# Dense attention of a graph network: one raise of the levels a step, 32 steps ahead, and shifts of rank 3

**Profiler page.** How to read it: one execution, slowest core, us unless ns; L and a number is a source line. 1 busy time by engine, 2 the same in 40 slices (tenths; PEclk the granted TensorE clock), 3 DMA queues, 4 the chain that set the end, 5 groups by cost and what they waited for, 6 DMA issues and landing times. The chain is left out here.

```text
span 4182.2 us, 43021 instructions
## 1 busy us (share of the span) xinstructions
PE 2873.2 (69%) x11840; PEld 1393.6 (33%) x11843; DVE 2392.9 (57%) x3860; ACT 1842.0 (44%) x2482; POOL 880.5 (21%) x953
## 2 busy tenths in 40 slices
PE   5777667633333333334898998888868988899885
PEld 3333557333333333333322222222253222222221
DVE  6889653111111111112678778888648888877886
ACT  2666413200000000000477667777716777767774
POOL 0000000277777777774000000000000000000000
PEclk9988789755555555555589889999958999978997
DMA  1333200611111111111003012030300030301200
GB/s 40 111 108 111 58 2 0 256 25 24 24 24 24 24 24 24 24 24 26 12 8 104 4 31 81 4 104 5 101 1 16 4 104 8 104 4 34 63 1 17
DMA packets 158766, 184.33 MB, mean 44 GB/s; under 512 B 30658, under 2 KB 111618, under 8 KB 158596
## 3 DMA queue, kind: packets, MB, share of 16 engines
q1 hardware_dynamic: 131980, 154.98, 12.6%
q0 software_dynamic: 26624, 27.32, 3.5%
HBM read 125.58 MB, written 56.64 MB: 44 GB/s over the span
## 5 line engine op out<-in xcount | busy, mean ns | idle before, releaser
L1418 PE MATMUL psum<-counts 128*65 128x270 f32 (+1 forms) x3200 | 1354.7, 549 | 114.6 <-DVE counts L1622 57.5
L1622 DVE SCALAR_TENSOR_TENSOR counts<-counts 128x782 f32<-128x782 f32 x800 | 773.0, 969 | 345.1 <-ACT counts L1503 344.8
L1186 PE MATMUL psum<-counts 128*128 128x64 f32 x1664 | 408.3, 427 | 730.6 <-DMA counts<-relation_table,counts 728.8
L1072 POOL DMA_INDIRECT counts<-relation_table,counts x832 | 839.5, 1009 | 285.8 <-issue 244.2
L1503 ACT ACTIVATE counts<-psum 128x782 f32<-128x782 f32 x800 | 655.6, 819 | 409.4 <-PE psum L1407 357.0
L1589 DVE SCALAR_TENSOR_TENSOR counts<-counts,a_level 128x782 f32<-128x782 f32 x768 | 789.1, 1027 | 21.7 <-DVE counts L1589 1.4
L1496 ACT ACTIVATE psum<-counts,a_src 128x782 f32<-128x782 f32 x800 | 732.3, 915 | 26.2 <-ACT counts L1503 0.4
L1108 DVE TENSOR_TENSOR counts<-iota,item_lists 128x512 f32<-128x512 f32 x208 | 143.9, 693 | 1028.9 <-PE psum L1186 1023.6
L1418 PEld LDWEIGHTS psum<-counts 128*65 128x65 f32 x3200 | 402.7, 146 | 944.8 <-issue 732.8
L1186 PEld LDWEIGHTS psum<-counts 128*128 128x128 f32 x1664 | 370.3, 327 | 769.3 <-issue 769.3
L733 ACT ACTIVATE stat<-stat,eps 128x25 f32<-128x25 f32 (+1 forms) x6 | 1.9, 317 | 1252.0 <-DVE stat L723 1252.0
(11 more groups left out here) (289 smaller groups left out, 1669.6 us busy)
## 6 DMA issues: line engine op xcount, KB each, us to landing
counts<-counts_table SPq DMA_DIRECT2D x200, 391.0 KB, 3.8
counts_table<-count_staging SPq DMA_DIRECT2D x25, 1600.0 KB, 7.1
counts<-relation_table,counts POOLq DMA_INDIRECT x832, 2.5
relation_table<-r_made SPq DMA_DIRECT2D x25, 512.0 KB, 2.6
counts<-a_dst_rows SPq DMA_DIRECT2D x32, 391.0 KB, 3.5
stored_lists<-counts SPq DMA_DIRECT2D x1, 832.0 KB
item_lists<-stored_lists SPq DMA_DIRECT2D x1, 832.0 KB
x_nodes<-in_x SPq DMA_DIRECT2D x1, 800.0 KB, 4.7
```

The source lines that it names most:

```text
L1072: nc.gpsimd.indirect_dma_start(out=rows[:, slot, u, :], out_offset=None, in_=table, in_offset=bass.IndirectOffsetOnAxis(ap=staged[:, half, ...
L1186: nc.tensor.matmul(core.psum[:, bass.ds(blocks[u] * D, D)], hots[:, slot, u, :], rows[:, slot, u, :], start=False, stop=True, skip_group_c ...
L1418: last = nc.tensor.matmul(sums_psum[:, lo:hi], att.values[:, j, u % HEADS, :], att.expd[:, n % WEIGHT_RING, lo:hi], start=(j == 0), stop=( ...
L1622: nc.vector.scalar_tensor_tensor(expd, expd, HUGE, att.slices[:, g % SLICE_RING, :], ALU.min, ALU.mult).then_inc(weighted, 1)
```

**Starting point.**

| what | before |
| --- | --- |
| median of 3 runs | 4195.23 us |
| the profiled execution's own time | 4183.99 us |
| its span in the profile | 4182.2 us |
| loop of steps, first attention layer | from 2046 to 3019 us of the span |
| loop of steps, second attention layer | from 3173 to 4136 us of the span |
| busy in the span | PE 2873.2 us, DVE 2392.9 us, ACT 1842.0 us |
| granted clock, mean of the span | 0.763 |

**Reference program.**

```python
xp = (x @ W).reshape(n, H, C)
a_s = (xp * att_src).sum(-1)
a_d = (xp * att_dst).sum(-1)
e = jax.nn.leaky_relu(a_s[src] + a_d[dst], 0.2)
m = jax.ops.segment_max(e, dst, num_segments=n)
ex = jnp.exp(e - m[dst])
denom = jax.ops.segment_sum(ex, dst, num_segments=n)
alpha = ex / (denom[dst] + 1e-16)
out = jax.ops.segment_sum(xp[src] * alpha[:, :, None], dst, num_segments=n)
```

**Modification.** The ring of slices grows from 29 to 32, with buffers of the attention laid out anew. Raises follow a schedule worked out ahead: at most two a step, up to 32 steps ahead, otherwise one a step, and never more than the slices that have arrived; turning and shifting follow at fixed distances behind the last raise of a unit. The source's part of a logit goes in as the exponential's bias, so the rank of the bf16 product falls from 15 to 3; its shifts lie twice, in rows 0 to 2 and 32 to 34, and the two halves of a chunk take one copy each, with a matrix of ones as weights. The transposes that made the source rows go away.

```diff
-SLICE_RING, SLICE_SEMS, WEIGHT_RING, ROW_RING = 29, 8, 4, 3
+SLICE_RING, SLICE_SEMS, WEIGHT_RING, ROW_RING = 32, 8, 4, 3
...
+SHIFT_PARTS, QUADRANT = 3, 32
+SHIFT_ROWS = QUADRANT + SHIFT_PARTS
+def raising_steps():
+    ahead, spare = STEPS + 7, SLICE_RING - STEPS
+    done, upto = STEPS, []
+    for n in range(UNITS * STEPS):
+        chunk_end = (n // (HEADS * STEPS) + 1) * HEADS * STEPS
+        arrived = chunk_end + spare + max(0, n - (chunk_end - STEPS) - 1)
+        done = max(done, min(done + 2, n + 1 + ahead, arrived, UNITS * STEPS))
+        upto.append(done)
+    return upto
+RAISED_UPTO = raising_steps()
+RAISED_AT = [0] + [next(n for n, done in enumerate(RAISED_UPTO) if done >= (u + 1) * STEPS) for u in range(1, UNITS)]
+SHIFT_AT, SHIFTS_TURNED_AT, SHIFTS_KEPT_AT = ([min(at + later, u * STEPS - 1) for u, at in enumerate(RAISED_AT)]
+                                              for later in (2, 5, 6))
...
-            pe.wait_ge(parts_ready, 1)
-            in_bf16 = psum[:, 4 * BANK:8 * BANK].bitcast(BF16)
-            for j in range(BLOCKS):
-                last = nc.tensor.transpose(in_bf16[0:RANK, j * P:(j + 1) * P], att.source_cols[:, j, :],
-                                           core.ident16[:, :])
-            last.then_inc(parts_turned, 1)
...
-                for lo, hi in HALVES_OF_CHUNK:
-                    last = nc.tensor.matmul(logits_psum(n)[:, lo:hi], att.source_rows[0:RANK, j * P:(j + 1) * P],
-                                            att.shift_rows[0:RANK, u % 2, lo:hi], start=False, stop=True,
+                for rows, (lo, hi) in zip(QUADRANTS, HALVES_OF_CHUNK):
+                    last = nc.tensor.matmul(logits_psum(n)[:, lo:hi], core.ones16[rows, :],
+                                            att.shift_rows[rows, u % 2, lo:hi], start=False, stop=True,
                                             skip_group_check=True)
...
-                    late = u % HEADS == NEW_CHUNK
-                    if j == (STEPS - 1 if late else 19):
+                    if n == RAISED_AT[u + 1] + 1:
                         turn_raised(u + 1)
-                    if j == (STEPS - 1 if late else 22):
+                    if n == SHIFTS_TURNED_AT[u + 1]:
                         turn_shifts(u + 1)
...
-                nc.scalar.activation(att.expd[:, n % WEIGHT_RING, :], logits_psum(n), ACT.Exp)\
+                nc.scalar.activation(att.expd[:, n % WEIGHT_RING, :], logits_psum(n), ACT.Exp,
+                                     bias=att.a_src2[:, n % STEPS, n // STEPS % HEADS:n // STEPS % HEADS + 1])\
                   .then_inc(exps_done, 1)
...
-                if j == 2 and u:
+                if j == 1 and u:
                     keep_sums(u - 1)
-                if u + 1 < UNITS and j == (STEPS - 1 if u % HEADS == NEW_CHUNK else 22):
+                if u + 1 < UNITS and n == SHIFTS_KEPT_AT[u + 1]:
                     keep_shifts(u + 1)
...
-                if u + 1 < UNITS:
-                    done, due = (j, j + 1) if late else (min(STEPS, (4 * j + 2) // 3), min(STEPS, (4 * j + 6) // 3))
-                    for m in range(done, due):
-                        raise_highest((u + 1) * STEPS + m)
-                    if j == (STEPS - 1 if late else 20):
-                        shift(u + 1)
+                for m in range(RAISED_UPTO[n - 1] if n else STEPS, RAISED_UPTO[n]):
+                    raise_highest(m)
+                if u + 1 < UNITS and n == SHIFT_AT[u + 1]:
+                    shift(u + 1)
```

More of the change, by code:

```diff
@@ L54 @@
 DST_BLOCKS = CHUNKS_OF_DST * PARTS
-SLICE_RING, SLICE_SEMS, WEIGHT_RING, ROW_RING = 29, 8, 4, 3
+SLICE_RING, SLICE_SEMS, WEIGHT_RING, ROW_RING = 32, 8, 4, 3
 FEATURES = D + 1
-RANK = 3 + 3 * HEADS
 HUGE = 1e30
@@ L1195 @@
 COUNTS_FREE = SLICE_RING * CHUNK * 4
[L1196 to L1199, removed]
+PER_UNIT = (([P, WEIGHT_RING, CHUNK], F32), ([P, ROW_RING, CHUNK], F32), ([P, WIDE], F32))
+HIGHEST_AT = COUNTS_FREE + 8 * PADDED
+PER_LAYER = (([P, 2, WIDE], F32), ([P, BLOCKS, HEADS, FEATURES], F32))
+WORK_AT = HIGHEST_AT
 FOLD_AT = WORK_AT + 4 * DST_BLOCKS * HD
+SHIFT_PARTS, QUADRANT = 3, 32
[13 more added lines that the diff above has]
+                                              for later in (2, 5, 6))
 class Attention:
@@ L1211, in __init__ @@
         self.turned = core.carve(COUNTS_FREE, ([P, 2, PADDED], F32))[0]
-        self.expd, self.dst_rows, self.summed, self.shift_rows = core.carve(COUNTS_FREE, *PER_UNIT)
-        self.highest, self.source_rows, self.values = core.carve(HIGHEST_AT, *PER_LAYER)
+        self.expd, self.dst_rows, self.summed = core.carve(COUNTS_FREE, *PER_UNIT)
+        self.highest, self.values = core.carve(HIGHEST_AT, *PER_LAYER)
+        self.shift_rows = sb("a_shift_rows", [P, 2, CHUNK], BF16)
         self.work = core.carve(WORK_AT, ([P, DST_BLOCKS, HD], F32))[0]
-        assert COUNTS_FREE + 8 * PADDED <= HIGHEST_AT
-        self.a_src, self.level, self.a_src8 = (sb(f"a_{n}", [P, BLOCKS, HEADS], F32) for n in ("src", "level", "src8"))
-        self.rest = sb("a_rest", [P, BLOCKS, HEADS], F32)
+        assert 4 * (CHUNK * (WEIGHT_RING + ROW_RING) + WIDE) <= 8 * PADDED
+        self.a_src, self.level, self.a_src8, self.a_src2 = (sb(f"a_{n}", [P, BLOCKS, HEADS], F32)
+                                                            for n in ("src", "level", "src8", "src2"))
         self.a_dst = sb("a_dst", [P, DST_BLOCKS, HEADS], F32)
-        self.source_cols = sb("a_source_cols", [P, BLOCKS, RANK], BF16)
-        self.shift_cols = sb("a_shift_cols", [P, HEADS, PARTS, RANK], BF16)
+        self.shift_cols = sb("a_shift_cols", [P, 2, PARTS, 2 * QUADRANT], BF16)
         self.ends, self.spread = sb("a_ends", [P, 2 * HEADS], F32), sb("a_spread", [P, 3, HEADS], F32)
@@ L1292, in attention_layer @@
     ends_ready, ends_turned, diag_ready, ends_spread = sem("ends"), sem("ends_t"), sem("diag"), sem("ends_s")
-    parts_ready, parts_turned, parts_kept = sem("parts"), sem("parts_t"), sem("parts_k")
+    biases_ready = sem("biases")
     projected, values_ready, ones_ready = sem("projected"), sem("values"), sem("ones")
@@ L1307, in attention_layer @@
     raised_psum = psum[:, 6 * BANK:6 * BANK + WIDE]
-    shifts_psum = core.bank(6).bitcast(BF16)[0:RANK, 0:WIDE]
+    shifts_psum = core.bank(6).bitcast(BF16)[0:SHIFT_ROWS, 0:WIDE]
     turned_sums_psum = core.bank(7)[:, 0:PARTS * FEATURES].rearrange("p (k f) -> p k f", f=FEATURES)
     HALVES_OF_CHUNK = ((0, BANK), (BANK, CHUNK))
+    QUADRANTS = (slice(0, SHIFT_PARTS), slice(QUADRANT, SHIFT_ROWS))
     NEW_CHUNK = HEADS - 1
@@ L1437, in turn_shifts @@
                     last = nc.tensor.transpose(shifts_psum[:, k * P:(k + 1) * P],
-                                               att.shift_cols[:, u % HEADS, k, :], core.ident16[:, :])
+                                               att.shift_cols[:, u % 2, k, 0:SHIFT_ROWS], core.ident16[:, :])
                 last.then_inc(shifts_turned, 1)
@@ L1447, in turn_sums @@
                 last.then_inc(sums_turned, 1)
-            pe.wait_ge(parts_kept, 1)
             pe.wait_ge(cleared, 2)
@@ L1479, in _ @@
                   .then_inc(rows_kept, 1)
[L1480 to L1483, removed]
             for j in range(BLOCKS):
@@ L1507, in keep_shifts @@
                 act.wait_ge(shifts_turned, u + 1)
-                nc.scalar.activation(att.shift_rows[0:RANK, u % 2, :], shifts_psum[:, 0:CHUNK], ACT.Copy)\
+                nc.scalar.activation(att.shift_rows[0:SHIFT_ROWS, u % 2, :], shifts_psum[:, 0:CHUNK], ACT.Copy)\
                   .then_inc(shifts_kept, 1)
@@ L1517, in _ @@
             act.wait_ge(seeded, 1)
+            act.wait_ge(biases_ready, 1)
             keep_shifts(0)
@@ L1550, in _ @@
             chain(nc.vector.tensor_scalar(att.a_src8[:, :, :], att.a_src[:, :, :], 0.8, None, ALU.mult))
[L1551 to L1558, removed]
+            chain(nc.vector.tensor_scalar(att.a_src2[:, :, :], att.a_src[:, :, :], 0.2, None, ALU.mult))
+            dve.sem_inc(biases_ready, 1)
             dve.wait_ge(ends_turned, 1)
@@ L1596, in shift @@
                 dve.wait_ge(raised_turned, u + 1)
[L1597 to L1601, removed]
+                chain(nc.vector.tensor_reduce(best, raised_psum.rearrange("p (k s) -> p k s", s=P), AX.X, ALU.max))
                 chain(nc.vector.tensor_scalar(best, best, spread_size[:, h:h + 1], spread_least[:, h:h + 1],
@@ L1606, in shift @@
                 chain(nc.vector.scalar_tensor_tensor(rest, a_dst, 0.2, top, ALU.mult, ALU.subtract))
[L1607 to L1615, removed]
+                if u >= 2:
+                    dve.wait_ge(shifts_turned, u - 1)
+                twice = lambda ap: ap.unsqueeze(2).to_broadcast([P, PARTS, 2])
+                parts = att.shift_cols[:, u % 2, :, :].rearrange("p k (q n) -> p k q n", n=QUADRANT)
+                for n in range(SHIFT_PARTS - 1):
+                    chain(nc.vector.tensor_copy(parts[:, :, :, n], twice(rest)))
+                    if n < SHIFT_PARTS - 2:
```

(6 more changed lines are left out.)

**Predicted.** VectorE was to bound a steady step at 1.985 us. From 4,195 us, 298 for the loops and 10 ahead of them came off and 80 for the clock went on, about 3,967; forecast 3,965, range 3,870 to 4,100.

**Effect.** The kernel now needs 7.1% less time.

The changed kernel takes 3885.14 us (median of four runs, 3883.56 to 3928.43); the kernel before took 4190.51 us on the same chip. The ratio is 0.9289, with a 95% interval of 0.9231 to 0.9348.

The account below looks back on a forecast made before the run.

Parts of the forecast that it names:

- the sum of a layer: One attention loop: 95 us of catching-up, 665 of steady and 59 of raise-free steps, about 819 us; 1,638 for both.
- 32 catching-up steps: In each layer's attention loop, 32 steps with two raises at 2.96 us each, 95 us.
- a steady step: An attention-loop step bound by VectorE: 1.83 us with one raise plus 0.155 for shift and normalisation, 1.985 us; 335 a layer.
- The 80 us for the clock: In the attention loops, a charge of 80 us for TensorE falling to half clock after pauses at shifts.
- a pause of up to 3 us at each shift: TensorE in the attention loops would pause up to 3 us at each shift under the new schedule.
- a sixth of the loops: Before the change, TensorE ran at half clock for about a sixth of the attention loops, often after pauses of some 2 us.
- only adds slack: Two bf16 multiplications per attention step, 0.43 of TensorE's 1.89 us, partly overlap in different quadrants; no time gain counted.
- Transposes and parts ahead of the loop, 10 us: Ahead of the attention loop, transposes and parts save perhaps 10 us more.

**Why the prediction was right, and where it was not.**

The measured 3,885 us lies in the forecast range of 3,870 to 4,100 us, 15 us above its lower end.

**The main cause.** The time fell from 4,190 to 3,885 us in the main because raises and shifts were moved: one raise on nearly every step, and far enough ahead that the shift never stands in the chain at a unit's end. With only this part of the change undone the kernel took 4,017 us, and its loops 133 us more. Two smaller parts do the rest: the two quadrants for the small bf16 products, and the copy of the sums one step earlier. All eight combinations of the three were run; half-clock steps are those of the 800 in which TensorE ran at half clock:

| raises and shifts | products in | copy of the sums | kernel, us | loops of the profiled execution, us | half-clock steps |
| --- | --- | --- | --- | --- | --- |
| new places | two quadrants | earlier | 3,885 | 1,634 | 10 |
| new places | two quadrants | later | 3,930 | 1,680 | 16 |
| new places | one quadrant | earlier | 3,927 | 1,669 | 21 |
| new places | one quadrant | later | 4,060 | 1,852 | 117 |
| old places | two quadrants | earlier | 4,017 | 1,767 | 29 |
| old places | two quadrants | later | 4,097 | 1,840 | 45 |
| old places | one quadrant | earlier | 4,152 | 1,889 | 99 |
| old places | one quadrant | later | 4,225 | 1,973 | 118 |

By the medians the new places are worth 132, 167, 225 or 165 us, by what else is in; the two quadrants 42, 130, 135 or 128; the earlier copy 44, 133, 80 or 73. Of the two smaller parts, one beside the new places does most of what both do. With all three undone, and ring, rank and bias as changed, the kernel took 4,225 us, no less than before; so the three are the whole gain. The runs of one kernel differ by up to 65 us among themselves, so differences of a few tens of us between these worths are not shown.

**Where the time came from, by the rows.** VectorE's idle time before the weighs fell from 345 to 96 us. An undisturbed unit of 25 steps went from 56.0 to 50.1 us; 30 such intervals make 177 us. The steps with TensorE at half clock went from 103 to 10; one of them takes 3.56 us where the mean step of an undisturbed unit took 56.0 / 25 = 2.24, so 93 steps make about 123 us. Together these two estimates make 300 us, and 297 were measured in the loops. This split cuts across the parts of the change. The new places by themselves do not keep the clock up: with them alone there were 117 half-clock steps, with none of the three 118. What they bring alone is the shorter unit, 52.0 us in place of 56.6 where the clock stays full. The clock was kept up when either of the two smaller parts stood beside them (16 and 21 steps); beside the old places the quadrants brought the steps down to 45, the earlier copy only to 99.

**The limit and the sum of a layer: right, the sum by misses that cancel.** The prediction named VectorE as the limit after the change, at 1.83 us for a weigh with one raise, and summed 819 us for a layer; the loops took 816.5 and 817.8 us, with VectorE busy 58.7 of 60 us. That the sum came out so close is luck in part. It counted 32 catching-up steps of two raises, 95 us. The loop begins with 25 raises done, so about 7 steps catch up; 25 steps at 2.00 and not 2.96 us are 24 us less. On the other side a steady step took 50.1 / 25 = 2.004 us instead of 1.985, some 7 us over 360 steps, and the units at chunk ends and behind them took 1.6 to 2.9 us longer, about 12 us in a layer. The sum also set every step at full clock, which came true only with the two smaller parts: with the new places alone the loops of the profiled execution took 1,852 us and not 1,638.

**The 80 us for the clock: wrong, and this is the step that made the forecast 80 us too high** (3,965 us against 3,885). It argued that a pause of up to 3 us at each shift would let TensorE fall to half clock, as pauses of 2 us had done before (it put the half clock at a sixth of the loops; 103 steps of 3.56 us are a fifth). Measured: 10 half-clock steps, 8 of them at the starts of the loops. The pause at a shift is 1.36 us, though the shift takes 2.85 us of VectorE, because TensorE was still at work on steps weighed ahead of it for the first 2.5 us; and the pause for the copy of the sums, which was the usual forerunner of the half clock with 1.96 us, is 0.59 us. That the copy had moved one step forward was in the diff and was not weighed at all: put back alone it costs 44 us.

**That the overlap of the two products "only adds slack": wrong.** With the two bf16 products of a step put back into one quadrant, and nothing else, the kernel took 3,927 us, 42 more: TensorE then needs 1.90 us a step instead of 1.78 and is busy 49.2 of the 50.7 us of a unit, which was 50.1, and it comes out of the half clock later at the starts of the loops (9 and 12 steps instead of 4 and 4). Beside the old places of the raises the same step back costs 135 us and brings 99 half-clock steps instead of 29. The Trainium skill, page "TensorE: Matmul & The Clock Gate", Part 3 on packing small matmuls, says that products in different row groups of 32 run at the same time; the trace agrees, with 0.32 us for the two instead of 0.43.

**Transposes and parts ahead of the loop, 10 us: wrong.** The stretch between the two loops is 157.4 us before and 157.0 after. The 25 transposes had taken 1.56 us of TensorE, and VectorE's work on the parts, some 2 us, lay in a wait for TensorE that was 8.6 us with it and is 11.1 without. What took up the rest is not shown.

**What was not in the sum and cost nothing.** The exponential with a source's bias takes 901 ns instead of 819, and ScalarE's two operations of a step take 1.78 us together; VectorE's 1.83 hides it. The Trainium skill, page "ScalarE: Activation LUTs", section "What ACT_TABLE_LOAD costs", gives about 93 ns for a bias that is read from memory for each partition; the trace shows 82 for this one.

**The lead and the even spread are both needed.** With raises one a step but at most 26 steps ahead instead of 32 the kernel took 4,013 us, as slow as with the old places: the turning, shift and copy stood in a chain at each unit's end, with 9.5 us between two exponentials there. An even load without the lead is worth nothing here. Nor is a free chain enough without the even load: with the old places the shift is done before the end in three units of four, but the raises are done some five steps before it, and VectorE was then busy 49.6 us of a unit of 55.2 us, against 48.8 of 50.1 after the change.

**What stays open.** Why the half clock can last so much longer with the products in one quadrant. The lengths are in the last section; no run here tells a cause.

**What to carry to other kernels.**

Work that a later stage needs in a chain (a maximum, then a transpose, then a small calculation) should be finished several steps before it is needed, even where the engine that does it is full, and its load should be even: with the lead the chain costs its own work alone, 2.85 us here, and without it 9.5 us stood between two exponentials in place of 1.83. Read the idle time in front of the limiting engine's main line, not its busy share; 345 us of waiting stood in the page. And when several parts of a change act on the same clock, undo them in pairs as well: undone one by one, these three showed 132, 44 and 42 us of a gain of 305, and two parts that looked small alone turned out, undone together, to cost 175.

**What the runs showed of the hardware that was not expected.**

How long TensorE stays at half clock is not told by the pause ahead of it. With the two small products in two quadrants, stretches at half clock were 1 or 2 steps long inside the loops and 4 at the starts, also behind pauses of 2.28 and 2.86 us. With them in one quadrant and the old places, a pause of 1.55 us was followed by 10 half-clock products in a row, some 35 us, in which TensorE had no gap in the records at all and the granted clock was 0.50; with one quadrant, the later copy and the new places, a pause of 1.81 us was followed by 13; with all three parts undone single stretches had up to 16 steps. One quadrant is not enough to make the clock fall: with the new places and the earlier copy, where the pauses for the copy are 0.47 us, it never fell inside the loops. The Trainium skill, page "TensorE: Matmul & The Clock Gate", in Part 1 on the clock gate, has it that activity releases the throttle; in these stretches of over 30 us of unbroken work at half clock the traces show the release late, and the measurement stands.
